# Rolling the middle sample pairs of two phases into hardware loops, with one wait moved

## The diff under test

In both phases the list of pairs is written out for the pairs 0, 1, 6 and 7 alone. The pairs 2 to 5 become two rounds of a hardware loop (`Fori`) on each engine, each round two pairs; inside it the pair's number is a register expression, and so are the counts of the waits and the places in DRAM. For the first pair of the FFN phase, TensorE's waits for `aug_ok` are put together: the wait before tile 2 (four counts, the parts of `aug_b`) and the one before the first correction (all five) are gone, and the wait ahead of the gate matmuls asks for all five counts where it asked for one. The fifth count is the last operation of `setup_sums` on VectorE, the low part of `aug_a` (L1418).

```diff
--- before.py
+++ after.py
@@ -845,8 +845,15 @@
         def pairs(eng, pair, tail):
 
 
-            for i in range(NPAIR):
-                pair(i, i % 2, i // 2)
+            pair(0, 0, 0)
+            pair(1, 1, 0)
+            if NPAIR > 4:
+                with eng.Fori(1, NPAIR // 2 - 1) as it:
+                    pair(2 * it, 0, it)
+                    pair(2 * it + 1, 1, it)
+            if NPAIR > 2:
+                pair(NPAIR - 2, 0, NPAIR // 2 - 1)
+                pair(NPAIR - 1, 1, NPAIR // 2 - 1)
             tail(NPAIR, 0, NPAIR // 2)
 
         least = lambda i, n: not isinstance(i, int) or i >= n
@@ -1001,8 +1008,6 @@
                     return pe.matmul(acc[b][:], ws[(WQ * o + k // CK) % WR][:, k % CK, a, :], x[:, k, :], start=start, stop=False)
                 if o >= RING or not first(i):
                     pe.wait_ge(x2_ok, OT * i + o - RING + 1)
-                elif o == 2:
-                    pe.wait_ge(aug_ok, OT // OG)
                 if o == 0:
                     for k in range(KT):
                         if k % CK == 0:
@@ -1035,7 +1040,6 @@
                 if o == 0:
                     if first(i):
                         pe.wait_ge(s_hi, 2 * (OT // OG))
-                        pe.wait_ge(aug_ok, OT // OG + 1)
                         pe.wait_ge(aug_hi, 2)
                     pe.wait_ge(arhs_ok, 2 * (i + 1))
                 pe.matmul(acc[o % RING][:], aug_a[:, o * P:(o + 1) * P], ar_a[:], start=False, stop=False)
@@ -1045,7 +1049,7 @@
 
                 if first(i):
                     pe.wait_ge(g_lo, 1)
-                    pe.wait_ge(aug_ok, 1)
+                    pe.wait_ge(aug_ok, OT // OG + 1)
                 else:
                     pe.wait_ge(arhs_ok, 2 * i)
                 for k in range(KT):
```

## What the kernel has to compute

```python
def reference(x, ctx_4096, ...):
    # x, ctx: 16 x 256 x 2048 float32
    x = x + _L0_xattn_ref(_layernorm(x), ctx_4096, ctx_4096)          # autocorrelation by FFT, top-k delays
    x = x + _L0_ffn_ref(_layernorm(x), W, b, A, B, gate_w, gate_b)    # 2048x2048 product + routed LoRA
    x = x + _L1_xattn_ref(_layernorm(x), ctx_4096, conv_w, ...)       # top-k channel masks, max/mean, conv gates
    x = x + _L1_ffn_ref(_layernorm(x), router_weight, ...)            # router over 64 experts, top 8, bias mix
    return x

# in _L0_ffn_ref
out = jnp.einsum('bsd,od->bso', hidden_states, W) + b
scores = x @ gate_w.T + gate_b
probs = jax.nn.softmax(scores, axis=-1)
routing_weights, selected = jax.lax.top_k(probs, TOPK)
lora_outputs = jnp.stack([x @ A[:r, :].T @ B[:, :r].T for r in RANKS], axis=1)

# in _L1_ffn_ref
logits = jnp.einsum('th,eh->te', flat, router_weight) + router_bias
topk_w, topk_idx = jax.lax.top_k(jax.nn.softmax(logits, axis=-1), K_TOP)
out = flat * w_sum + bias_mix
```

## The kernel as it stood

| | |
|---|---|
| time, median of 3 runs | 3409.46 us (3404.86 to 3416.73) |
| profiled execution: time, span | 3404.86 us, 3403.1 us |
| granted TensorE clock, mean | 0.959 |
| busy: PE, DVE, ACT, POOL | 3055.5 (90%), 2719.1 (80%), 2253.5 (66%), 1576.6 (46%) us |
| instructions | 46570 |
| main FFN matmuls (L1001), first to last start | 1345.5 to 2903.5 us |

### Profiler output for the unedited kernel

How to read it: one execution, slowest core, us unless ns; L and a number is a source line. 1 busy time by engine, 2 the same in 40 slices (tenths; PEclk the granted TensorE clock), 3 DMA queues, 4 the chain that set the end, 5 groups by cost and what they waited for, 6 DMA issues and landing times. The chain is left out here.

```text
span 3403.1 us, 46570 instructions
## 1 busy us (share of the span) xinstructions
PE 3055.5 (90%) x12866; PEld 1612.4 (47%) x12866; DVE 2719.1 (80%) x7110; ACT 2253.5 (66%) x5864; POOL 1576.6 (46%) x1100
## 2 busy tenths in 40 slices
PE   2999999999999996899999999999999999368897
PEld 1566566565665664444444444444444444223332
DVE  1899999999999996676878879697878879668775
ACT  6777777777877852665676758576676756475561
POOL 3888888888888884001212221121212220035565
PEclk8999999999999998999999999999999999588887
DMA  5455545545555425254654747374654745525552
GB/s 185 151 162 179 176 152 160 171 150 166 165 152 174 151 90 166 73 160 120 168 157 137 211 123 203 106 193 150 170 156 132 211 125 135 147 103 194 214 210 99
DMA packets 273891, 531.67 MB, mean 156 GB/s; under 512 B 34566, under 2 KB 134665, under 8 KB 250905
## 3 DMA queue, kind: packets, MB, share of 16 engines
q1 hardware_dynamic: 244380, 421.67, 39.6%
q10 hardware_dynamic: 18240, 71.34, 8.0%
q0 software_dynamic: 11008, 35.66, 3.2%
HBM read 400.57 MB, written 128.02 MB: 155 GB/s over the span
## 5 line engine op out<-in xcount | busy, mean ns | idle before, releaser
L1001 PE MATMUL acc<-xh,wq 128*128 128x512 f16 x4096 | 1205.4, 381 | 48.2 <-DMA wq<-w_split 20.8
L1001 PE MATMUL acc<-xl,wq 128*128 128x512 f16 x2048 | 758.6, 380 | 0.0
L1229 ACT ACTIVATE unused<-c_first,minus_guess 128x256 bf16<-128x256 f32 x1024 | 505.1, 494 | 287.4 <-DVE minus_guess L1536 220.9
L1001 PEld LDWEIGHTS acc<-xh,wq 128*128 128x128 f16 x4096 | 399.9, 99 | 535.6 <-DVE xr L1662 23.3
L930 POOL DMA_DIRECT2D c_first<-ctx_pairs x120 | 66.6, 556 | 868.9 <-DVE mk L1587 858.8
L1001 PEld LDWEIGHTS acc<-xl,wq 128*128 128x128 f16 x2048 | 200.8, 98 | 243.0 <-issue 2.4
L422 PEld LDWEIGHTS bu<-m_iz,zf 128*128 128x128 f32 x2048 | 282.5, 194 | 53.5 <-issue 39.4
L422 PE MATMUL bu<-m_iz,zf 128*128 128x128 f32 (+2 forms) x2048 | 297.1, 304 | 8.2 <-POOL zf L272 8.2
L441 PE MATMUL bx<-m_ic,pf 128*128 128x256 f32 x1024 | 242.0, 390 | 12.9 <-POOL pf L272 12.9
L441 PEld LDWEIGHTS bx<-m_ic,pf 128*128 128x128 f32 x1024 | 192.6, 193 | 43.0 <-POOL pf L272 13.7
L272 POOL TENSOR_TENSOR zf<-prod_e 128x1024 f32<-128x1024 f32 x64 | 151.0, 2360 | 131.3 <-DVE prod_e L607 131.2
(11 more groups left out here) (337 smaller groups left out, 7005.7 us busy)
## 6 DMA issues: line engine op xcount, KB each, us to landing
wq<-w_split SPq DMA_DIRECT2D x512, 256.0 KB, 3.2
x_first<-x SPq DMA_DIRECT2D x16, 2048.0 KB, 7.7
c_first<-ctx SPq DMA_DIRECT2D x64, 512.0 KB, 6.6
xt<-xT SPq DMA_DIRECT2D x64, 512.0 KB
x_pairs<-xo SPq DMA_DIRECT2D x64, 512.0 KB, 3.3
c_first<-ctx_pairs POOLq DMA_DIRECT2D x128, 256.0 KB, 4.8
x<-xn_pairs SPq DMA_DIRECT2D x32, 1024.0 KB, 6.2
out_pairs<-ost SPq DMA_DIRECT2D x32, 1024.0 KB, 4.8
```

What stands on the lines that cost most here:

```text
L1001: return pe.matmul(acc[b][:], ws[(WQ * o + k // CK) % WR][:, k % CK, a, :], x[:, k, :], start=start, stop=False)
L1229: act.activation(signs[:, u // 2, t] if n == COUNTS - 1 else unused[u % 2][:], ct[k % CR][:, t], ACT.Sign, bias=guess[q % 2][:, u:u + 1], ...
```

## Timing with the edit

The edit cost 0.6% of the run time.

The changed kernel took 3432.03 us (median of 8 runs, 3426.1 to 3440.04) against 3410.07 us before (8 runs, 3404.37 to 3420.84): a ratio of 1.006, 95% interval 1.0044 to 1.0077, so about 22 us slower by the medians and 20 by the ratio. The profiled execution has a span of 3433.8 us at a mean granted clock of 0.957. That is 30.7 us more than the profiled execution before, which was one of the fastest of its kernel; of these, 8.5 us lie behind the FFN phase.

A forecast was written before the change was run, and what follows sets the result against it. It took TensorE as the limit in the FFN phase and engines waiting in turn in the experts phase. Losses of 7.5 + 16 + 18 + 10 = 51 us, no work removed, gave 3461 us, range 3420 to 3540.

The forecast's parts named there:

- FFN loop: FFN phase, pairs 2 to 5: computed wait counts at an assumed 0.1 us each, mostly hidden; 16 us in all.
- The 4 us a pair: FFN phase, looped pairs: the part of VectorE's and TensorE's register work assumed not hidden in idle time or under queued matmuls.
- Experts loop: Experts phase, pairs 2 to 5: about 45 waits a pair at 0.1 us almost bare, 4.5 us a pair, 18 in all.
- Jumps: Both phases: the jumps of two loops, with a stop at entry and at the way back, 10 us.
- Moved wait: FFN phase, pair 0: gate matmuls held until VectorE's last constant, aug_a, ends; about 7.5 us of idle TensorE.
- its way to a time that isn't slower: Register work hidden under queued work, late gates absorbed at TensorE's 6.33 us gates_sb wait: about 3412 us; within 0.3% 0.12.

## Review

### Why the prediction had the sign right and the size wrong

The forecast was 3461 us, 51 us slower; the kernel took 3432.03 us, 22 us slower than 3410.07, inside the forecast range of 3420 to 3540 but less than half of the forecast loss.

**The main cause.** The loss is the register work of VectorE and ScalarE in the looped pairs of the FFN phase: the instructions that compute the counts of their waits in registers. With only these two engines looped there, the kernel was slower by 0.58% (0.37 to 0.80%), as much as with the full change (0.60%, 0.44 to 0.77%). The two engines pass each other small operations: VectorE moves 8 threshold guesses, ScalarE counts against them, 16 times a pair. Each such step waits for the one before, so a count that is computed between two steps is in the open: the gap in front of the new guess (`minus_guess`) rose from 34 to 125 ns. Longer register instructions, of some 200 ns, stand in front of VectorE's masked maxima (`cf`). Bare register time is 1.0 to 1.5 us a pair on VectorE and 1.0 to 1.3 us on ScalarE. It adds up: in pair 3 VectorE's eviction of tile 0 is on time and that of tile 6 is 2.58 us late, of which 0.64 us came up in front of `minus_guess` and 1.05 in front of `cf`. TensorE needs that eviction at the end of tile 9 (the tenth of a pair's 16), to start tile 10, and loses 2.0 to 2.7 us there in each looped pair, 9.4 us in all, and about as much again in the tiles behind. The tiles behind also scatter by some us without any loop, so how their part comes about is less well shown. VectorE looped alone cost 7 us, all engines but VectorE 4 us, which is not clear of nothing, and the two engines together 20 us. Up to tile 9 the parts add: that eviction was 1.95 us late with VectorE alone looped, 0.62 with all engines but VectorE, and 2.58 with all five. Whether they also only add over the whole kernel, the intervals don't tell, and ScalarE looped alone wasn't run.

**FFN loop, forecast 16 us: the size held by luck.** With the loops and the moved wait in the FFN phase alone the kernel was 0.47% slower, 16 us. But I had priced VectorE's register work at 30 us a pair, 0.1 us for each of some 300 waits, and the trace has 10.6 us (42.5 us in four pairs). The price of 0.1 us was assumed, and no row had it; it was near VectorE's mean of 84 ns and far from ScalarE's 36, and VectorE has 127 register instructions a pair and not 300. The 4 us a pair that I let through were a guess and no reading, and I had left ScalarE out of the term, which has more register instructions than VectorE (888 against 510 in the four pairs) and without which VectorE's loop costs 7 us. Part of the 4 us was to be TensorE's own, and TensorE's share is zero: tiles 0 to 8 of the looped pairs were unchanged to 0.01 us. TensorE has 123 register instructions in four pairs, 4.4 us, not 80 a pair at 0.1 us.

**Experts loop, forecast 18 us: nothing. This is the largest miss.** With the experts phase (the last one, with the router) alone looped, the ratio was 1.0001 (0.9983 to 1.0019), at most some 6 us. The step that failed is the overlap: I had put 45 waits a pair at 0.1 us almost bare on the chain. I had reasoned that operations that follow each other within 0.03 us leave no room for a computed count. The records show where the room is: the register instruction (40 ns, or 85 to 92 ns for several steps at once) is done while the operation ahead of it, 160 to 1220 ns long, still runs. In this loop only 0.6 us of VectorE's register work, in all four pairs together, fell into idle time of the engine, against 5.4 us in the FFN loop. The router's small operations on VectorE start at the same intervals as before, to 0.01 us. A dependent chain isn't a bare chain: it is bare only where the count isn't computed before the operation ahead has ended. For the places in the FFN phase where it came too late I can show the gap, not why the register instruction ran late there and not in the routing.

**Jumps, forecast 10 us: nothing that can be seen at the end of the path.** The 10 us were assumed, without a row. VectorE did stand still at the way back of the FFN loop, ahead of work that had nothing else to wait for:

```profile
2192.32 0.69 DVE L1438 TENSOR_TENSOR red<-red,sq 128x512 f32<-128x512 f32 x1
2195.55 0.49 DVE L1527 BATCH_NORM_STATS2 st<-c_first 128x6 f32<-128x128 f32 x2 [2.55 <-issue]
2197.85 1.26 DVE L1527 BATCH_NORM_STATS2 st<-c_first 128x6 f32<-128x128 f32 x6 [1.81 <-issue]
```

That is 4.4 us, and the pair that holds it, pair 4, grew by 3.6 us, about as much as pair 2 (3.3) and less than pair 3 (6.5) or pair 5 (4.8), in which VectorE has no way back, with its first nine tiles unchanged: VectorE caught up before TensorE needed it. The Trainium skill, "Runtime: NRT & Kernel Launch", section on instruction fetch mechanics, says that a taken branch whose target isn't among the two pages of instructions that the engine holds stalls it until the target page has been fetched. The gap at the way back fits that: 2.83 us lie between VectorE's branch record and its next one, and when the loop was left VectorE had no such gap; no run here shows the fetch itself. On TensorE the branch record lasts 3.8 us, and 17 matmuls start meanwhile. The Trainium skill, "Advanced Engine Details and Errata", section on engine queue depths, gives TensorE a queue of 64 instructions and VectorE one of 8 on this chip. No run here measures a depth; that TensorE ran on through its branch and VectorE did not goes the same way.

**Moved wait, forecast 7.5 us: given back within two tiles.** The wait itself was read rightly, 7.53 us of idle TensorE. But a later wait of 6.33 us for the gates' copy from ScalarE stood behind it, and ScalarE makes that copy behind a step of its own search, whenever the gates are done: it began at 1398.79 us before and at 1398.02 after. The wait vanished, and with it a stretch of 10.2 us at the lower clock (from 1395.5 us), in place of which a shorter one of 6.8 us came earlier. Tile 1 of the first pair was 9.2 us longer and tile 2 9.5 us shorter. With the wait moved alone the kernel was at 0.9987 of before (0.9973 to 1.0001). The prediction had named this as its way to a time that isn't slower; it should have been in the sum.

So of four terms, 7.5 + 16 + 18 + 10, only the second is there, at 16 to 20 us by the ratios of the three kernels that contain the loops of VectorE and ScalarE.

### What to carry to other kernels

In this kernel a computed semaphore count cost time only where it wasn't worked out while its engine was busy, and where the lateness then reached an engine without slack: look for chains of short operations between two engines, and for the engine whose slack is already spent, not for the number of waits. A total of waits is a poor mark too, as it moved by 7 us here between two executions without a loop; how late the same operation starts in both traces shows where the time adds up. Where a wait is moved ahead, read what the same engine waits for next: if that is another engine's work that doesn't depend on the moved start, the two waits overlap, and their sum is too much, as here. Loops and unrolled code can be mixed by engine, since the order is kept by counts alone; here rolling TensorE, GpSimd and SyncE added nothing that could be measured to the cost of rolling VectorE and ScalarE.

### What the runs showed of the hardware

- With the full change a register instruction of a single step took 40 to 52 ns on VectorE and 35 to 53 on ScalarE, a fused one of several steps 46 to 224 and 37 to 98 ns; bare, in front of a dependent operation, one of 40 ns made the gap 90 ns longer (34 to 125 ns).
- Most register work lay under a running operation of its engine: of VectorE's 42.5 us in the FFN loop 5.4 us fell into idle time, of its 10.9 us in the experts loop 0.6.
- The way back of a loop stopped VectorE for 2.55 and 1.81 us in the FFN phase, and for 0.48 us in the shorter body of the experts phase; leaving the loop left no such gap. ScalarE's records have the same hole at the way back of the FFN loop, 2.45 us from its branch to its next one. TensorE showed no gap over 0.35 us at either end of the FFN loop.
- After a stop of 2.57 us TensorE's granted clock was 0.57 over the next 3.43 us, so a late eviction can cost somewhat more than its wait. It isn't so each time: in this execution the clock fell to the lower level (1.2 GHz) behind tile 9 of the pairs 2 and 3, and stayed at the higher one behind that of the pairs 4 and 5:

```profile
2073.97:2077.40 3.43, 3.43 (x10) 1.24 (x11) 3.37 (x18) 3.10 (x14) 1.18 (x3) 0.57 0.44 140
```
